# Layer 3's MLP normalises on ScalarE, and filler matmuls stand in the first and last quad of every attention

## The edit

In layer 3 the normalisation ahead of the MLP moves from VectorE (a subtraction and a multiplication in one instruction for each pair) to ScalarE (one activation for each pair, with scale = inverse deviation and bias = minus mean times inverse deviation). GpSimd makes that bias in two more small multiplications per quad, during layer 3's attention. In every attention of every layer TensorE also gets matmuls whose result is not read: 392 columns wide in each slot of the last quad, 256 wide there and in the first slot after it, 512 wide in the slots around the first quad and behind the last.

```diff
+        negone = sb("negone", [PAIR, QUAD])
...
@@ gpsimd
                         pool.tensor_tensor(rstd[:, four], rstd[:, four], neghalf[:, :], ALU.pow).then_inc(s_rstd, 1)
+                        if l == LAYERS - 1:
+                            minus = mean_count(first)
+                            pool.tensor_tensor(nmr[:, four], mv[:, four, 0], negone[:, :], ALU.mult).then_inc(l_neg, 1)
+                            pool.wait_ge(s_rstd, count + 1)
+                            pool.wait_ge(l_neg, minus)
+                            stand(pool)
+                            pool.tensor_tensor(nmr[:, four], nmr[:, four], rstd[:, four], ALU.mult).then_inc(l_nmr, 1)
@@ scalar, mlp
+                        if l == LAYERS - 1 and i.static and i.index == -2:
+                            act.wait_ge(l_nmr, lbase + NQ // 2)
+                            stand(act)
+                        if l == LAYERS - 1 and i.static and i.index == 3:
+                            act.wait_ge(l_nmr, lbase + NQ)
+                            stand(act)
+                        if l == LAYERS - 1 and on(2):
+                            p = i + 2
+                            mwait(m_t, i)
+                            for j in range(QUAD):
+                                pair = p.index * QUAD + j
+                                at = bass.ds(pair, 1)
+                                last = act.activation(xn4[:, s, j, :], x[:, xb + pair, :], ACT.Identity,
+                                                      bias=nmr[:, at], scale=rstd[:, at])
+                            last.then_inc(m_xn, 1)
@@ tensor
-                    def busy(bank, times):
+                    def busy(bank, times, wide=512):
                         for _ in range(times):
-                            pe.matmul(ps[:, bank, :], ident[:, :], w2[:, :, :, :].rearrange("p l c n -> p (l c n)")[:, 0:512], start=True, stop=True)
+                            pe.matmul(ps[:, bank, 0:wide], ident[:, :], w2[:, :, :, :].rearrange("p l c n -> p (l c n)")[:, 0:wide], start=True, stop=True)
@@ tensor, attend, in each slot s
+                            if i.static and on(0) and not on(1):
+                                busy(X_BANK, 1, 392)
                             if s == 0 and on(1):
...
                             if s == 3 and on(-1):
+                                if i.static and not on(0):
+                                    busy(1, 1)
                                 wait(a_o, i - 1)
...
                             if s == 3 and on(2):
+                                if early(l, i) and i.index == -1:
+                                    busy(4, 1)
                                 wait(a_xn, i + 2)
...
                             if on(-1) if s == 0 else on(0):
                                 wait(a_pte, before)
+                                if i.static and i.index == 0 and s > 1:
+                                    busy(4, 1)
+                                if i.static and on(-1) and not on(1):
+                                    busy(4, 1, 256)
                                 wait(a_exp, prior)
@@ vector, mlp
-                        if l > 0 and i.static and i.index == -2:
+                        if 0 < l < LAYERS - 1 and i.static and i.index == -2:
...
-                        if l > 0 and i.static and i.index == 3:
+                        if 0 < l < LAYERS - 1 and i.static and i.index == 3:
...
-                        if on(2):
+                        if not last_layer and on(2):
                             p = i + 2
                             mwait(m_t, p - 2)
                             for j in range(QUAD):
```

More of the change, by code:

```diff
@@ L212, in build @@
         s_rstd = sem("token_rstd_ready")
+        l_nmr = sem("ln3_token_shift_ready")
+        l_neg = sem("ln3_token_mean_negated")
         m_xn, m_c2, m_t, m_h, m_w1, m_g, m_w2, m_res = (sem(n) for n in (
@@ L543, in _ @@
             pool.memset(eps[:], EPS)
+            pool.memset(negone[:], -1.0)
             pool.memset(neghalf[:], -0.5).then_inc(s_memset, 1)
@@ L566, in norm, with mean_count @@
                                                ALU.pow).then_inc(s_pow, 1)
+                    def mean_count(first):
+                        count = g * NQ + first.index // QUAD + 1
+                        return count if first.static else pool.snap(count)
                     def token_rstd(first, phase):
```

## What the kernel has to compute

```python
h = _ln(x, ln1_g, ln1_b)
h = jnp.roll(h, (-SS, -SS), axis=(1, 2))
...
attn = jnp.einsum('wqhd,wkhd->whqk', q * scale, k)
attn = attn + rel_bias[None]
...
attn = jax.nn.softmax(attn.reshape(B * nW, NH, N, N), axis=-1)
o = jnp.einsum('whqk,wkhd->wqhd', attn, v).reshape(B * nW, N, C)
o = o @ proj_w + proj_b
...
x = x + o
m = _ln(x, ln2_g, ln2_b)
m = jax.nn.gelu(m @ fc1_w + fc1_b, approximate=False)
m = _ln(m, ln3_g, ln3_b)
m = m @ fc2_w + fc2_b
return x + m
```

## The kernel as it stood

| | |
|---|---|
| median of three runs | 8839.68 us (8834.63 to 8981.02) |
| profiled execution | 8886.33 us, span 8884.5 us, mean granted clock 0.955 |
| busy share of the span | TensorE 92%, VectorE 70%, GpSimd 60%, ScalarE 56% |
| chain that ended last | TensorE 59%, VectorE 15%, issue 14% |
| ScalarE, per quad of layer 3's MLP, 2160 to 2280 us | L745 674 ns, L752 1151 ns, L757 1183 ns |
| ScalarE's L727, 98 x 588 elements | 577 ns |
| 40 us of layer 3's MLP, 2200 to 2240 us | TensorE busy 34.74, VectorE 33.31, ScalarE 19.15, GpSimd 25.10, clock 0.96 |
| 40 us of layer 2's MLP, 8280 to 8320 us | TensorE busy 37.83, VectorE 27.52, clock 1.00 |

### Its profile

One profiled execution on the slowest core, in us unless ns is written; L12 is line 12 of the kernel. 1 busy time (PEld: TensorE's weight loads), 2 busy tenths in 40 slices (PEclk: granted clock), 3 DMA queues, 4 the chain that ended last, 5 costly groups with the idle time before them and its releaser, 6 DMA issues.

```text
span 8884.5 us, 314705 instructions
## 1 busy us (share of the span) xinstructions
PE 8196.6 (92%) x111012; PEld 6127.2 (69%) x111012; DVE 6205.6 (70%) x18728; ACT 4967.4 (56%) x8608; POOL 5359.1 (60%) x6466
## 2 busy tenths in 40 slices
PE   3999999998999999999889999999989999999996
PEld 1767777776676777777667777777666777777765
DVE  3667767767677576776777677676676767777676
ACT  1665747545475474654557466574546747566453
POOL 6665646556576465655668566565557846556564
PEclk8799999999799799999999999999999999999998
DMA  2000010000001001000001101000000110000001
GB/s 40 18 16 8 15 26 15 10 13 11 6 19 32 9 14 26 15 10 12 12 8 21 30 13 23 18 14 4 20 4 17 22 24 15 7 13 13 8 16 22
DMA packets 596899, 142.05 MB, mean 16 GB/s; under 512 B 595660, under 2 KB 596256, under 8 KB 596471
## 3 DMA queue, kind: packets, MB, share of 16 engines
q1 hardware_dynamic: 574102, 131.41, 7.5%
q10 hardware_dynamic: 16865, 3.97, 0.3%
q0 software_dynamic: 5504, 1.21, 0.1%
HBM read 31.68 MB, written 19.27 MB: 6 GB/s over the span
## 4 chain that ended last, share of the span: by engine, by line
PE 59%; DVE 15%; issue 14%; DVEq 4%; POOL 3%; ACT 3%; ACTq 1%; POOLq 0%; DMA 0%
PE ps L845 12%; PE ps L891 10%; PE ps L833 7%; PE ps L807 7%; PE ps L852 5%; PE ps L936 5%; PE ps L907 4%; DVE bst L954 4%; PE ps L876 3%; PE ps L868 3%; DVE xn L1073 3%; ACT PT L727 2%; DVE agg L962 2%; PE ps L883 2%; DVEq L1073 2%
## 5 line engine op out<-in xcount | busy, mean ns | idle before, releaser
L602 POOL TENSOR_TENSOR S<-S,mx 113x588 f32<-113x588 f32 (+1 forms) x2048 | 2065.6, 1009 | 1732.2 <-DVE mx L1115 1728.6
L727 ACT ACTIVATE PT<-ps 98x588 f32<-98x588 f32 (+1 forms) x2048 | 1182.7, 577 | 1324.7 <-PE ps L891 1318.2
L845 PEld LDWEIGHTS ps<-Vbd,PT 98*49 98x49 f32 x40960 | 1158.2, 130 | 701.8 <-issue 646.8
L1113 DVE TENSOR_TENSOR S<-ps,bias 113x588 f32<-113x588 f32 (+1 forms) x1536 | 962.9, 627 | 895.9 <-PE ps L833 895.8
L845 PE MATMUL ps<-Vbd,PT 98*49 98x18 f32 (+1 forms) x40960 | 1372.7, 205 | 185.4 <-ACT PT L727 106.7
L891 PE MATMUL ps<-ident,S 113*98 113x113 f32 x10240 | 1399.9, 269 | 28.7 <-ACT S L709 28.3
L891 PEld LDWEIGHTS ps<-ident,S 113*98 113x98 f32 x10240 | 1088.4, 132 | 479.9 <-issue 388.7
L1115 DVE TENSOR_REDUCE mx<-S 113x12 f32<-113x588 f32 (+1 forms) x2048 | 1359.6, 664 | 70.5
L907 PEld LDWEIGHTS ps<-w,G 128*98 128x98 f32 x12288 | 1152.8, 169 | 221.6 <-DVE x L1180 90.6
L709 ACT ACTIVATE S<-S 113x588 f32<-113x588 f32 (+1 forms) x2048 | 1240.2, 606 | 43.6 <-POOL S L602 37.9
L907 PE MATMUL ps<-w,G 128*98 128x96 f32 (+1 forms) x12288 | 1167.3, 252 | 29.6 <-DVE x L1180 29.1
(11 more groups left out here) (100 smaller groups left out, 10446.2 us busy)
## 6 DMA issues: line engine op xcount, KB each, us to landing
Vbd<-Vd SPq DMA_DIRECT2D x1536, 41.3 KB
Vbd<-Vd SPq DMA_DIRECT2D x512, 38.3 KB
mask<-L_conv_mask_matrix_dram SPq DMA_DIRECT2D x256, 37.5 KB
x<-x_dram SPq DMA_DIRECT2D x48, 84.0 KB
out_dram<-x SPq DMA_DIRECT2D x48, 84.0 KB
x<-x_dram SPq DMA_DIRECT2D x228, 10.5 KB
out_dram<-x SPq DMA_DIRECT2D x228, 10.5 KB
out_dram<-x SPq DMA_DIRECT2D x180, 18.4 KB
```

The costliest lines, as they stand in the source:

```text
L602: pool.tensor_tensor(v, v, m, ALU.subtract).then_inc(a_sub, 1)
L727: act.activation(PT[:, (s + 3) % 4, 0:blocks, :, :].rearrange("p (b t) w n -> p b (t w) n", b=banks), PTps[:, PT_BANK[l] - 3:PT_BANK[l] - ...
L845: last = pe.matmul(Ops[ROW2 * w:ROW2 * w + N, p, b, :].rearrange("p (a n) -> p a n", a=2), PT[:, p, b, w, :], v, start=True, stop=True)
```

## Timing with the edit

The edit saved 3.8% of the run time.

The changed kernel takes 8523.77 us (8519.52 to 8529.28, four runs). The kernel before, run beside it, took 8872.53 us (8834.63 to 8981.02). The ratio is 0.962, with a 95% interval of 0.957 to 0.968: about 3.8% faster, far outside the forecast range. The scatter fell too, from 146 us to 10 us.

The account below looks back on a forecast made before the run. It took VectorE's normalisation to bound layer 3's MLP, with TensorE the next limit. Gains of 90 - 12 + 20, about 100 us, gave 8740 us, range 8640 to 8835.

Parts of the forecast that it names:

- 90 us for the move: Layer 3's MLP: 0.7 us saved on each of the 128 quads of four groups by normalising on ScalarE, 90 us.
- 20 us for the fillers: All attentions: 60 us gained from clock drops, less 40 us for the new matmuls, 20 us net.
- That layer 3's MLP was held back by VectorE, and that ScalarE had room: Layer 3's MLP: VectorE's normalisation kept TensorE idle 13.1 of 120 us; ScalarE's added work stays under 5.5 us a quad.
- The 6.3 us: Layer 3's MLP: time one quad takes before the change, from 19 quads in 120 us.
- the 5.5 us: Layer 3's MLP: TensorE's need per quad, the next limit, from its 34.74 busy us in 40 us.
- the mean of 651 ns: Layer 3's MLP: VectorE's normalisation time for a pair, taken as 2.6 us a quad.
- ScalarE's price: Layer 3's MLP: four calls a quad at 577 ns, at most 2.3 us beside 3.0 us of its own.
- GpSimd's two new operations: Layer 3's attention: the subtraction starts 0.6 us later, mostly absorbed; charged 0.1 us a quad, 12 us.
- The short drops of the clock: Ends of attentions: sixteen drops of 14 to 22 us cost some 8 us each, 120 us; half go, 60 us.
- The fillers' own cost: Last quad of each attention: charged 2.5 us an attention, 40 us; the first quads' fillers fit their waits.
- The strongest way to the other side: Drops move into the MLP's start, costs of 80 + 77 us against 45 gained, 8950 us; slower by over 2%: 0.04.

## Looking back

### Why the prediction was wrong

**The main cause.** The kernel gained twice over: about 160 us from taking the normalisation of layer 3's MLP off VectorE, and the rest, 120 to 190 us depending on how much time at half clock the runs of the kernel before happened to have, from matmuls without a reader (fillers) that keep TensorE's clock from falling. With all the fillers alone it took 8684 us beside 8804 us, and with the move to ScalarE on top 8524 us. The prediction had 90 us for the move, less 12 us for GpSimd's new work, and 20 us for the fillers.

**That layer 3's MLP was held back by VectorE, and that ScalarE had room: right in mechanism, mis-sized.** The prediction took a quad at 6.3 us, TensorE's own need at 5.5 us, and so 0.7 us saved, 90 us in all. The 6.3 us holds: from gelu to gelu a quad takes 6.3 to 6.4 us over the whole stage before, with 6.7 us in most of the steady part. The step that failed is the 5.5 us. A quad takes 5.1 us after, 1.3 us less, and the stage fell from 236 to 261 us a group to 197 to 218, 41 us each, 164 us in all. TensorE's busy time of 34.74 in 40 us had been taken for its need, but at a clock of 0.96 and beside idle time its records are longer than the work asks (a w1 matmul 531 ns before, 497 ns after). In the changed kernel it is busy for 40 of 40 us and does 335 matmuls instead of 265. Some 0.4 us of the quad was thus taken for work and was slack.

**Why VectorE was slow there was not asked.** The prediction used the mean of 651 ns for a normalisation of 98 x 96, though in the same 120 us the instruction has a median of 329 ns and a longest of 1868:

```profile
L1073 DVE TENSOR_SCALAR xn<-x,mv,rstd x76: 315/329/1868, 2161.3 to 2279.2; 98x96 f32 x76
```

Four normalisations beside GpSimd's instructions of 1 us, in the kernel before (start, length):

```profile
2199.56 1.02 POOL L652 TENSOR_TENSOR r<-vp,neghalf 98x4 f32<-98x4 f32 x1 [2.72 <-DVE vp L1195]
2199.69 2.93 DVE L1073 TENSOR_SCALAR xn<-x,mv,rstd 98x96 f32 x4 [0.29 <-issue]
...
2200.55 1.04 POOL L638 TENSOR_TENSOR x<-x,c 98x384 f32 x1
...
2201.55 1.00 POOL L645 TENSOR_TENSOR room<-room 128x392 f32<-128x392 f32 x1
```

With three of GpSimd's operations narrowed to four elements and VectorE left with all its work, the mean fell from 677 to 329 ns, the stage from 238.5 to about 205 us, and the kernel from 8684 to 8552.6 us. So 131 us, against the 160 us of the move to ScalarE, can be had by making GpSimd light. The Trainium skill (SBUF — State Buffer, "Who interferes with whom") says that VectorE and GpSimd share a pair of ports of SBUF under an exclusive lock, that a `tensor_scalar` in a two-port mode takes it, that whoever comes second waits for the whole instruction, and that ScalarE never waits. The 677 and 329 ns agree with it, and so does ScalarE's 455 ns a pair, the same in shortest and longest to 6 ns; which mode VectorE's instruction runs in, no run here shows.

**ScalarE's price.** The prediction bounded it by 577 ns, and that held: 455 ns a pair. By the Trainium skill (ScalarE: Activation LUTs, "What ACT_TABLE_LOAD costs") it would be an estimated 280 + 93 + 0.833 x 96 = 453 ns with scale and bias both from memory. The trace agrees.

**GpSimd's two new operations: charged 12 us, cost about 3 us.** The subtraction behind them starts 0.54 us later, about as forecast, but the attention of layer 3 grew by only 0.8 us a group, from 263.4 us with all the fillers alone to 264.2 us. Most of the wait was absorbed.

**The short drops of the clock: the price was right where it was checked, the fate was wrong.** The prediction priced sixteen drops at 8 us each and let half of them go. The trace has 14 of them, of 14 to 27 us, at the sixteen ends of an attention, and in the changed kernel none of over 7 us is left there. At the end of layers 1 and 2's attentions a drop cost 7.4 to 9.0 us, by the same work done once without a drop in the kernel before. Layer 0's and layer 3's were worth less: with them gone layer 0's attentions fell by 2.4 us, with the fillers in.

**The fillers' own cost: charged 2.5 us an attention, and that is about what it is.** At the end of layer 1's attention the same matmuls take 19.67 us at full clock without fillers and 22.43 us with them, 2.8 us more. Those around the first quad cost 0.5 to 0.7 us in a 12-head attention (375.1 us for layer 1's without them, 375.7 to 375.8 with them, both at full clock). In layer 3's attention all of them together cost 1.8 us a group more than the clock there gave back (261.6 to 263.4 us). Set against the drops, the fillers brought 39.9 us in the MLPs of layers 1 and 2 and 8.7 us in the undisturbed attentions, and lost 7 us in layer 3's: some 41 us where the prediction had 20. The failed step is that half of the drops would stay.

**What the prediction left out altogether: the long stretches.** In the trace before it, three stretches of 106 to 126 us ran at half clock from 10 to 14 us after the start of an attention, and the three stages that hold them lost 151 us; with a fourth, where 27 us at half clock stood at the start, it is 163 us, as much as the whole of layer 3's gain. The prediction spoke only of drops of 14 to 22 us at the end of attentions. The fillers around the first quad are what removes the long ones: alone they give 8741 us with a scatter of 25 us, where the kernel before ranges over 147 us, and when they alone are taken out of the changed kernel it goes from 8524 to some 8723 us, with 389 us of layer 3's last attention at half clock (412 us for the stage, 264 with them). The scatter of the kernel before is the clock's: its fastest and slowest runs beside the experiments are 8729 us at a mean granted clock of 0.976 and 9042 us at 0.934, by an estimate from these two clocks 770 us more at half clock, 0.40 us of time for each of them. The fillers at the end alone do not protect: with only those the kernel took 8861 to 9156 us, and three of its four runs were slower than any of the kernel before beside them. Why it lost more to half clock is not settled. Waits of TensorE of 0.4 to 1.1 us at the start of an attention came ahead of the 389 us stretch, but the same waits stood in three other groups of that execution without a fall. What decides it stays open.

**The two parts depend on each other.** The move to ScalarE alone gained 65 us at the median (8739 against 8804 us): its profiled execution spent 413 us on end at half clock in one of layer 3's attentions, 148 us lost. With the fillers in place it gained 160 us. The strongest way to the other side that the prediction named, drops that only move on into the MLP's start, did not happen: with the fillers at the end in place the MLPs of layers 1 and 2 took 157.7 us and not 163.6, whether or not those around the first quad stood too.

### What to carry to other kernels

Look for where the granted clock falls and for how long before pricing anything else: a fall at a stage boundary can hold for the whole of the next stage, as for 389 us here, and a kernel whose times scatter, as this one's by 147 us, may have just that. Put work without a reader into TensorE's waits at the start of a stage first, then at its end, price it at a place where the clock stays up without it, and compare kernels at several executions each. Take an engine's need for a piece of work from a stretch where that engine never waits: TensorE's was 5.1 us a quad and not the 5.5 us of its busy time. Where an instruction's mean is twice its median, ask which other engine it waits for: moving it to a third engine, or lightening the other one, may both give back that wait, here 160 and 131 us.

### What was not expected of the hardware

- Half clock lasted although TensorE had no idle time. Its records filled 40 of 40 us at 0.50 for 389 and 413 us in 4-head attention and for 126 us in 12-head attention, while the same work at full clock shows 38.0 of 40 us busy (38.6 with 12 heads) and stays at 1.00. The records are really slower: 393 matmuls in 40 us instead of 668. A full busy row is therefore no sign that the clock will come back. The Trainium skill (TensorE: Matmul & The Clock Gate, "What's actually happening") says that "activity releases the throttle"; these stretches of full busy records were not released, and here the measurement decides.
- Lost time is a little less than half of the time at half clock: 53.9 us of 133 us in layer 1's attention, 147 us of 389 us in layer 3's.
- The same instructions with the same waits (1.11, 0.56, 0.55 and 0.38 us) were followed by 389 us at half clock in one group and by a clock of 1.00 in another group of the same execution.
- After the move VectorE's four-element operation on vp takes 874 ns instead of 170, and a four-element square 745 ns instead of 162, beside the same GpSimd instructions of 1 us. TensorE waited for neither.
